# The last attention's pairs staged further apart: order of products and scores, mask, exponential and sums

## The chip, the cores and the metric

One core of a Trainium2 chip runs the kernel, as one program with five instruction queues. TensorE (PE in the profile) multiplies and transposes into PSUM, eight banks of 512 float32 columns on 128 partitions. VectorE (DVE), ScalarE (ACT) and GpSimd (POOL) compute, and SyncE (SP) starts transfers. Each engine works through its own queue in order, and they wait for each other by semaphores. The metric is the device time of one execution in microseconds (us), so lower is better. Before the change it is 1648.52 us, the median of three runs from 1646.42 to 1648.57.

## The reference

Four layers of cross attention and feed forward follow one another, on 32 sequences of 128 tokens of width 128, with 77 context rows of width 96. The change is in the attention of the last layer only:

```python
xn = layernorm(x, ln_x_g, ln_x_b)             # x: the context, 77 rows
ln = layernorm(latents, ln_l_g, ln_l_b)       # latents: the 128 tokens
q = ln @ Wq.T
kv = jnp.concatenate([xn @ Wkv.T, ln @ Wlkv.T], axis=1)
k, v = (kv[..., :INNER], kv[..., INNER:])
q, k, v = (split_heads(q), split_heads(k), split_heads(v))   # 2 heads of 64
qn = rmsnorm(q, qn_g) * SCALE
kn = rmsnorm(k, kn_g)
attn = jnp.einsum('bhid,bhjd->bhij', qn, kn)
attn = jnp.where(full_mask[:, None, None, :], attn, -jnp.finfo(attn.dtype).max)
attn = jax.nn.softmax(attn, axis=-1)
out = jnp.einsum('bhij,bhjd->bhid', attn, v)
return out @ Wo.T + bo
```

A head's query thus meets 205 keys: 77 from the context, which can be masked, and 128 from the tokens.

## The kernel before

The stage handles the 32 sequences as 16 pairs (`g3, N3 = 2, NB // 2`), and each engine has a function of its own (`attn3_pe`, `attn3_act`, `attn3_pool`, `attn3_dve`). `steps` calls `step(n, u)` for n = 0, 1, 2 and so on, with the middle steps in a hardware loop. The order of the statements inside `step` is therefore the order of the engine's queue, and `within(n, a, b)` says for which n a statement exists. A step deals with several pairs at once: statements guarded by `within(n, 1, ...)` belong to pair n-1, those by `within(n, 2, ...)` to pair n-2. The keys and values of the context (`kc`, `vc`) were computed in an earlier stage.

A pair passes these stations, with the lines of the kernel before:

- VectorE adds the rows that GpSimd fetched from memory (L1174) to the tokens, L1220, and takes mean and variance, L308, L311 and L1225 (`stats`). GpSimd raises the variance to the power -1/2, L1166. VectorE normalises, L330.
- TensorE transposes, L1056. ScalarE copies out and applies the gain, L1129. TensorE multiplies by the joined weights, L1081: this is "the product", 384 columns of query, key and value in banks 1 and 2.
- ScalarE squares query and key, L1134, and copies the value, L1138. VectorE sums the squares, L1262, L1264, GpSimd takes the power -1/2, L1191, VectorE multiplies, L1272.
- TensorE transposes query and key, L1049. ScalarE copies them, L1123 and L1124. TensorE forms the scores in banks 4 and 5, L1072.
- VectorE adds the mask, finds the maximum of each row and head and subtracts it, L1247 to L1257. ScalarE takes the exponential in place, L1150. VectorE sums, inverts and multiplies, L1282 to L1286.
- TensorE transposes the probabilities, L1090 and L1091, through bank 6, half a pair at a time; ScalarE copies them, L1144, L1145. TensorE multiplies by the values, L1101, L1103, ScalarE copies, L1154, and TensorE applies the output weights, L1062. VectorE adds the result and the bias, L1235 and L1238.

The waits `at_least` guard buffers: scores may not overwrite banks 4 and 5 before VectorE is done with them (`shift`), and the normalised tokens `xn` have one buffer. GpSimd takes rows three pairs ahead.

## Time and profile before

| | before |
|---|---|
| median of 3 runs | 1648.52 us (1646.42 to 1648.57) |
| the profiled execution | 1649.62 us, its span 1647.9 us |
| TensorE matmul busy | 1324.4 us, 80% |
| VectorE busy | 912.6 us, 55% |
| ScalarE busy | 688.4 us, 42% |
| GpSimd busy | 394.7 us, 24% |
| mean granted TensorE clock | 0.851 of full speed |

The span is counted from the first to the last instruction of one execution. A share of busy time is a mean over a dozen stages that have different limits, so it does not say what bounds the last attention. For that the rows are taken from its own stretch, which begins with the fetching of rows near 1341 us and ends with the last bias near 1555 us. The first scores start at 1361.99 us and the sixteenth at 1538.77 us. The granted clock is given as a share of full speed: 1.0 is the 2.4 GHz level and 0.5 the 1.2 GHz level, and a mean between them says how the stretch was divided. A row of TensorE may stand for several records of one matmul. Idle time in a row is put down to the engine that let the waiting one go.

### The profile page before, as it was taken

To read this page: it belongs to the slowest core of one execution; us is meant where nothing else is said; L and a number is where in the kernel's file an instruction comes from. 1 tells how busy PE (TensorE), PEld (TensorE's weight loads), DVE (VectorE), ACT (ScalarE), POOL (GpSimd) and SP (SyncE) were. 2 spreads that over 40 slices of the span, in tenths; PEclk is the share of its full clock that TensorE was granted. 3 is DMA by queue.
4 is the path that set the end of the run, shared out by engine and by line. 5 is a ranking of instruction groups with operands and counts; after the bars stand their busy time and mean duration, and the time that the engine had idled before them with its cause. 6 is when DMAs were issued, how large, how long until landed. Compare 5 with 4: busy or idle time off the path is not lost.

```text
span 1647.9 us, 26714 instructions
## 1 busy us (share of the span) xinstructions
PE 1324.4 (80%) x7807; PEld 1056.1 (64%) x7808; DVE 912.6 (55%) x2540; ACT 688.4 (42%) x1565; POOL 394.7 (24%) x561
## 2 busy tenths in 40 slices
PE   7999862639988999999987999775079956777588
PEld 6999751317768999999975666555046635565446
DVE  4888664310015777777774566576013337778643
ACT  4667521214435666666642343342023314444331
POOL 1111026750004333333210000112600024443210
PEclk9999956559998999999985899795579977778679
DMA  8100100133320000000021000000121100000001
GB/s 209 75 0 0 30 10 32 40 111 90 109 64 20 14 13 13 11 11 13 10 111 50 4 10 6 1 1 23 45 95 40 41 26 13 11 13 7 1 13 38
DMA packets 56611, 58.55 MB, mean 36 GB/s; under 512 B 12674, under 2 KB 46514, under 8 KB 55410
## 3 DMA queue, kind: packets, MB, share of 16 engines
q1 hardware_dynamic: 50411, 45.26, 9.1%
q0 software_dynamic: 6144, 12.60, 2.6%
q8 instruction: 30, 0.49, 0.1%
q14 instruction: 26, 0.21, 0.0%
HBM read 35.98 MB, written 21.86 MB: 35 GB/s over the span
## 4 chain that ended last, share of the span: by engine, by line
PE 67%; DVE 13%; POOL 8%; issue 6%; DMA 2%; ACT 2%; DVEq 1%; POOLq 1%; SPq 0%; ACTq 0%
PE bank L374 12%; PE bank L482 7%; PE bank L497 6%; POOL slots_x L1653 5%; PE bank L1474 5%; PE bank L1935 4%; PE bank L1817 4%; PE bank L1827 3%; PE bank L1482 3%; PE bank L523 3%; PE bank L509 3%; PE bank L1072 3%; PE bank L1953 2%; PE bank L1331 2%; DVE sb_X L2066 1%
## 5 line engine op out<-in xcount | busy, mean ns | idle before, releaser
L374 PE MATMUL bank<-sb_ctxT,sb_fold 96*128 (+1 forms) x1536 | 250.8, 299 | 9.6 <-POOLq L284 9.0
L374 PEld LDWEIGHTS bank<-sb_ctxT,sb_fold 96*128 96x128 f32 x1536 | 217.5, 194 | 10.7 <-POOLq L284 9.2
L482 PE MATMUL bank<-sb_work 128*128 128x128 f32 x960 | 136.0, 278 | 2.0 <-issue 1.8
L316 POOL TENSOR_TENSOR sb_ve<-sb_mv,sb_epss 128x1 f32<-128x1 f32 (+1 forms) x104 | 20.6, 198 | 470.8 <-DVE sb_mv L311 470.8
L482 PEld LDWEIGHTS bank<-sb_work 128*128 128x128 f32 x960 | 119.9, 191 | 4.8 <-issue 2.1
L578 ACT COPY sb_work<-bank 128x256 f32<-128x256 f32 (+1 forms) x160 | 78.2, 489 | 106.2 <-PE bank L509 103.5
L1482 PEld LDWEIGHTS bank<-sb_w,sb_hid 128*128 128x128 f32 x704 | 88.7, 192 | 40.2 <-issue 26.3
L1653 POOL DMA_INDIRECT slots_x<-sb_xall,sb_raw x96 | 93.1, 970 | 82.5 <-DVE sb_raw L1732 29.4
L1474 PE MATMUL bank<-sb_xall,sb_w 128*128 (+1 forms) x224 | 111.1, 615 | 2.1 <-DVE sb_X L2039 1.2
L2066 DVE SCALAR_TENSOR_TENSOR sb_X<-bank,sb_gates,sb_X 128x128 f32 (+1 forms) x256 | 82.4, 349 | 43.7 <-PE bank L1482 29.2
L673 DVE TENSOR_REDUCE sb_top<-bank 128x6 f32<-128x462 f32 (+1 forms) x160 | 85.7, 536 | 35.6 <-PE bank L497 35.6
L686 DVE TENSOR_REDUCE sb_tot<-sb_score 128x6 f32<-128x462 f32 (+1 forms) x160 | 80.9, 523 | 40.1 <-ACT sb_score L565 40.0
L2000 DVE TENSOR_TENSOR sb_hid<-bank,sb_hid 128x512 f32<-128x512 f32 x39 | 27.0, 691 | 134.3 <-ACT sb_hid L1976 134.3
L617 POOL DMA_INDIRECT sb_xall<-slots_y,sb_ga x64 | 89.6, 1399 | 37.7 <-POOL sb_ga L613 26.8
L1482 PE MATMUL bank<-sb_w,sb_hid 128*128 128x128 f32 x704 | 92.0, 278 | 5.1 <-ACT sb_hid L1522 4.2
L675 DVE TENSOR_TENSOR sb_score<-bank,sb_top 128x462 f32<-128x462 f32 (+1 forms) x160 | 86.8, 543 | 5.5
L565 ACT ACTIVATE sb_score<-sb_score 128x462 f32<-128x462 f32 (+1 forms) x160 | 84.2, 526 | 4.7 <-DVE sb_score L675 4.6
L1881 DVE TENSOR_TENSOR sb_silu<-bank,sb_work 128x512 f32<-128x512 f32 x16 | 11.1, 692 | 130.3 <-PE bank L1827 130.3
L394 ACT COPY sb_raw<-bank 128x308 f32<-128x308 f32 (+1 forms) x128 | 59.0, 467 | 54.5 <-PE bank L374 54.1
L587 ACT COPY sb_work<-bank 128x256 f32<-128x256 f32 (+1 forms) x160 | 80.2, 501 | 1.2 <-PE bank L523 1.2
L1935 PE MATMUL bank<-sb_raw,sb_xnT 128*128 x156 | 78.8, 629 | 1.6 <-ACT sb_xnT L1968 1.3
L523 PE MATMUL bank<-sb_ident,sb_score 128*128 128x128 f32 x480 | 79.0, 273 | 1.3 <-DVE sb_score L692 1.2
(249 smaller groups left out, 2759.3 us busy)
## 6 DMA issues: line engine op xcount, KB each, us to landing
slots_x<-sb_w SPq DMA_DIRECT2D x4, 1024.0 KB, 13.5
sb_w<-in_L_w SPq DMA_DIRECT2D x16, 256.0 KB, 3.0
sb_score<-slots_x SPq DMA_DIRECT2D x16, 256.0 KB, 2.7
slots_y<-sb_silu SPq DMA_DIRECT2D x16, 256.0 KB, 2.3
sb_raw<-in_L_w SPq DMA_DIRECT2D x1, 4096.0 KB, 14.5
sb_score<-slots_x SPq DMA_DIRECT2D x39, 64.0 KB, 1.8
slots_y<-sb_silu SPq DMA_DIRECT2D x39, 64.0 KB, 1.5
sb_fold<-in_L_w SPq DMA_DIRECT2D x1, 2048.0 KB, 19.2
```

The lines of the kernel that those rows point to most:

```text
L374: ins = pe.matmul(dst[:, 2 * i * S2:2 * (i + 1) * S2], fold_w[:, (h + i) * P:(h + i + 1) * P], ctxT[:, ds(first_seq * S2, 2 * S2)], start= ...
L482: ins = pe.matmul(bank[7][:, 0:D], probsT[:, i * P:(i + 1) * P], vals[:, i * P:(i + 1) * P], start=(i == 0), stop=(i == a.wide // P - 1))
L497: pe.matmul(bank[c][:, 0:k * S2], xnT[:, u, 0:P], keys(a, q)[:, u, h:h + k, :].rearrange("p h j -> p (h j)"), start=True, stop=True).then_ ...
L523: ins = pe.transpose(ring(a, "p", c)[:, i * P:(i + 1) * P], score[:, 1 - u, (first + i) * P:(first + i + 1) * P], ident[:, :])
L617: pool.indirect_dma_start(arrived[:, u, k, :], None, slots_y, bass.IndirectOffsetOnAxis(ap=slot_now[:, u, k:k + 1], axis=0))\
L673: dve.reduce_max(top[:, h:h + k], heads_of(bank[c][:, 0:k * S2]), AX.X).then_inc(s.top, 1)
L675: dve.tensor_tensor(heads_of(score[:, u, h * S2:(h + k) * S2]), heads_of(bank[c][:, 0:k * S2]), top[:, h:h + k].unsqueeze(2).to_broadcast( ...
L1474: ins = pe.matmul(up_bank(f, slot, half)[:, :], w1[:, p, o:o + P], xall[:, ds(g * G * P, G * P)], start=True, stop=True)
L1482: ins = pe.matmul(bank[6 + (1 - u)][:, i * D:(i + 1) * D], hid[:, 1 - u, c, i * P:(i + 1) * P], w2[:, p, c, :], start=(c == 0), stop=(c == ...
L1653: pool.indirect_dma_start(slots_x, bass.IndirectOffsetOnAxis(ap=slot_in[:, c:c + 1], axis=0), tokens[:, b, :], None).then_inc(loads.scatte ...
L1935: ins = pe.matmul(bank[1 + 2 * u + half][:, :], xnT[:, u, 0:P], up_w[:, ds(e * 2 + half, 1), :].rearrange("p a n -> p (a n)"), start=True, ...
L2066: ins = dve.scalar_tensor_tensor(out=x, in0=y[:, i, :], scalar=gate, in1=x, op0=ALU.mult, op1=ALU.add)
```

## The change

Eight separate PSUM tensors become one with eight banks, so that one VectorE instruction can reach over two banks. The names in the program change from `bank` to `banks`, the addresses do not.

In the order of the work, the product of pair n now stands ahead of the scores of pair n-1 on TensorE, and the input of pair n+1 is transposed a step earlier. The first half of the probabilities of pair n-2 is transposed ahead of the scores of pair n-1, the second half behind. Statistics run two pairs ahead and the fetching of rows four, and `xn` has two buffers.

In the softmax, the mask is added to the scores in PSUM by one instruction over both banks, one more finds all maxima, and one multiplies them by minus the scale. ScalarE takes the exponential straight from PSUM in four instructions, one for each row block and head, with the negated maximum as bias, and returns the four sums itself. The subtractions and VectorE's sum over 820 columns are gone. The exponential of pair n-2 opens ScalarE's step, and the inverse and the multiplication open VectorE's. VectorE normalises query and key with one instruction in place of two. The bias is added by GpSimd.

```diff
--- before.py
+++ after.py
-        bank = [ctx.enter_context(nc.psum_tensor(f"bank{i}", [P, BANK], F32)) for i in range(8)]
+        psum = ctx.enter_context(nc.psum_tensor("banks", [P, 8, BANK], F32))
+        bank = [psum[:, i, :] for i in range(8)]
...
+        sc_ps = psum[:, 4:6, 0:2 * KL].rearrange("p h (t j) -> p h t j", t=2)
+        qk_ps = psum[:, 1:3, 0:256].rearrange("p t (h d) -> p t h d", d=HD)
+        neg3, mx3 = top[:, 0:4], top[:, 4:8]
...
                 if within(n, 0, N3):
-                    pe.wait_ge(s.xn, n + 1)
...
+                    pe.wait_ge(s.xt_sb, n + 1)
+                    at_least(pe, s.v_sb, n)
...
-                        ins = pe.transpose(bank[0][:, i * P:(i + 1) * P], xn[:, i, :], ident[:, :])
...
+                        ins = pe.matmul(bank[1 + i][:, 0:384], xnT[:, u, i * P:(i + 1) * P], wl, start=True, stop=True)
+                    ins.then_inc(s.qkv_ps, 1)
+                if within(n, 0, N3 - 1):
+                    turn_input(n + 1, 1 - u)
...
+                if within(n, 2, N3 + 2):
+                    pe.wait_ge(s.probs, n - 1)
+                    turn_probs(n - 2, u, 0)
                 if within(n, 1, N3 + 1):
...
-                    at_least(pe, s.shift, n - 1)
+                    at_least(pe, s.ex, n - 1)
...
                     ins.then_inc(s.s_ps, 1)
-                if within(n, 0, N3):
...
-                    pe.wait_ge(s.xt_sb, n + 1)
...
-                        ins = pe.matmul(bank[1 + i][:, 0:384], xnT[:, u, i * P:(i + 1) * P], wl, start=True, stop=True)
-                    ins.then_inc(s.qkv_ps, 1)
...
+                    turn_probs(n - 2, u, 1)
...
                 u = q % 2
+                if within(n, 2, N3 + 2):
+                    act.wait_ge(s.shift, n - 1)
+                    at_least(act, s.pt_ps, 2 * (n - 3))
+                    for i in range(g3):
+                        for h in range(2):
+                            k = 2 * i + h
+                            ins = nc.scalar.activation(sc3[:, u, i, h, :], bank[4 + h][:, i * KL:(i + 1) * KL], ACT.Exp,
+                                                       bias=neg3[:, k:k + 1], scale=HD ** -0.5,
+                                                       accum_out=tot[:, k:k + 1])
+                    ins.then_inc(s.ex, 1)
...
-                    act.wait_ge(s.xt_ps, n + 1)
...
+                if within(n, 0, N3 - 1):
+                    copy_input(n + 1, 1 - u)
...
-                if within(n, 1, N3 + 1):
-                    act.wait_ge(s.shift, n)
-                    e = sc3[:, 1 - u, :, :, :].rearrange("p t h j -> p (t h j)")
-                    nc.scalar.activation(e, e, ACT.Exp, scale=HD ** -0.5).then_inc(s.ex, 1)
...
             rstds(0, 0)
             gather(2, 0)
+            rstds(1, 1)
+            gather(3, 1)
...
                 if within(n, 0, N3):
...
+                    pool.wait_ge(s.sr, n + 1)
+                    pool.tensor_tensor(sr2[:, :], sr[:, :], mhalf[:, 0:8], ALU.pow).then_inc(s.sr2, 1)
+                if within(n, 0, N3 - 2):
+                    rstds(n + 2, u)
...
-                if within(n, 0, N3 - 3):
-                    gather(n + 3, 1 - u)
...
+                if within(n, 3, N3 + 3):
...
+                    x = X[:, ds((n - 3) * g3, g3), :]
+                    pool.tensor_tensor(x, x, l3bo[:, :].unsqueeze(1).to_broadcast([P, g3, D]), ALU.add)\
+                        .then_inc(s.x, 1)
+                if within(n, 0, N3 - 4):
+                    gather(n + 4, u)
...
+            steps(pool, step, N3 + 3, 4, 7)
...
             stats(0, 0)
-            ln_apply(dve, s, 0, 0, g3, s.xt_ps)
+            stats(1, 1)
+            apply(0, 0)
+            apply(1, 1)
...
             def step(n, u):
+                if within(n, 2, N3 + 2):
+                    e = sc3[:, u, :, :, :].rearrange("p t h j -> p (t h) j")
+                    dve.wait_ge(s.ex, n - 1)
+                    dve.reciprocal(rec[:, 0:4], tot[:, 0:4]).then_inc(s.rec, 1)
+                    dve.wait_ge(s.rec, n - 1)
+                    dve.tensor_tensor(e, e, rec[:, 0:4].unsqueeze(2).to_broadcast([P, 4, KL]),
+                                      ALU.mult).then_inc(s.probs, 1)
+                if within(n, 0, N3):
+                    dve.wait_ge(s.sq, n + 1)
...
+                    dve.wait_ge(s.ss, n + 1)
+                    dve.tensor_scalar(sr[:, :], ss[:, :], 1.0 / HD, RMS_EPS ** 2, ALU.mult, ALU.max).then_inc(s.sr, 1)
...
                     dve.tensor_tensor(x, bank[7][:, 0:256].rearrange("p (t d) -> p t d", t=2), x, ALU.add)\
                        .then_inc(s.added, 1)
-                    dve.wait_ge(s.added, n - 2)
-                    dve.tensor_tensor(x, x, l3bo[:, :].unsqueeze(1).to_broadcast([P, g3, D]), ALU.add)\
-                       .then_inc(s.x, 1)
-                if within(n, 1, N3 + 1):
-                    mb = maskb[:, ds((n - 1) * g3 * S2, g3 * S2)].rearrange("p (t j) -> p t j", t=2)
-                    e = sc3[:, 1 - u, :, :, :]
...
-                        dve.tensor_tensor(e[:, :, h, 0:S2], sbank(h)[:, :, 0:S2], mb, ALU.add).then_inc(s.m2, 1)
-                        dve.reduce_max(ltop[:, :, h], sbank(h)[:, :, S2:KL], AX.X).then_inc(s.m3, 1)
-                    dve.wait_ge(s.m2, n * 2)
-                    dve.reduce_max(ctop, e[:, :, :, 0:S2], AX.X).then_inc(s.m3, 1)
-                    dve.wait_ge(s.m3, n * 3)
-                    dve.tensor_tensor(mx, ctop, ltop, ALU.max).then_inc(s.m4, 1)
...
-                    dve.tensor_tensor(e[:, :, :, 0:S2], e[:, :, :, 0:S2],
-                                      mx.unsqueeze(3).to_broadcast([P, 2, 2, S2]), ALU.subtract)
-                    for h in range(2):
-                        ins = dve.tensor_tensor(e[:, :, h, S2:KL], sbank(h)[:, :, S2:KL],
-                                                mx[:, :, h].unsqueeze(2).to_broadcast([P, 2, P]), ALU.subtract)
-                    ins.then_inc(s.shift, 1)
-                if within(n, 0, N3):
...
+                if within(n, 0, N3 - 2):
...
-                        ins = dve.tensor_tensor(
...
-                            bank[1 + i][:, 0:256].rearrange("p (h d) -> p h d", d=HD),
-                            sr2[:, 4 * i:4 * i + 4].unsqueeze(2).to_broadcast([P, 4, HD]), ALU.mult)
-                    ins.then_inc(s.qk, 1)
-                if within(n, 0, N3 - 1):
...
+                    dve.tensor_tensor(qkn[:, u, :].rearrange("p (t h d) -> p t h d", t=2, h=4), qk_ps,
+                                      sr2[:, :].rearrange("p (t h) -> p t h", t=2).unsqueeze(3)
+                                      .to_broadcast([P, 2, 4, HD]), ALU.mult).then_inc(s.qk, 1)
                 if within(n, 1, N3 + 1):
...
-                    et = e.rearrange("p t h j -> p (t h) j")
-                    dve.reduce_sum(tot[:, 0:4], et, AX.X).then_inc(s.tot, 1)
...
+                    mb = maskb[:, ds((n - 1) * g3 * S2, g3 * S2)].rearrange("p (t j) -> p t j", t=2)\
+                        .unsqueeze(1).to_broadcast([P, 2, 2, S2])
+                    dve.wait_ge(s.s_ps, n)
+                    dve.tensor_tensor(sc_ps[:, :, :, 0:S2], sc_ps[:, :, :, 0:S2], mb, ALU.add).then_inc(s.m2, 1)
+                    dve.wait_ge(s.m2, n)
+                    dve.reduce_max(mx3.rearrange("p (t h) -> p h t", t=2), sc_ps, AX.X).then_inc(s.m3, 1)
+                    dve.wait_ge(s.m3, n)
+                    dve.tensor_scalar(neg3, mx3, -HD ** -0.5, None, ALU.mult).then_inc(s.shift, 1)
+                if within(n, 0, N3 - 2):
+                    apply(n + 2, u)
```

TensorE, in the loop of the stage, kernel before (each row is an instruction form: line, operation, destination and sources, size and count):

```order
L1049 MATMUL bank<-sb_ident,sb_qkn 128x128 x4
L1053 REGISTER_ALU
L1056 MATMUL bank<-sb_ident,sb_xn 128x128 x2
L1060 REGISTER_ALU
L1062 MATMUL bank<-sb_l3w,sb_raw 128x128 x2
L1072 MATMUL bank<-sb_hid 128x205 x4
L1081 MATMUL bank<-sb_l3w,sb_xnT 128x384 x2
L48 REGISTER_ALU
L1090 MATMUL bank<-sb_ident,sb_raw 77x128
```

The same place after the change:

```order
L1069 MATMUL banks<-sb_ident,sb_qkn 128x128 x4
L1073 REGISTER_ALU
L1076 MATMUL banks<-sb_l3w,sb_xnT 128x384 x2
L1045 REGISTER_ALU
L1048 MATMUL banks<-sb_ident,sb_xn 128x128 x2
L1081 REGISTER_ALU
L1083 MATMUL banks<-sb_l3w,sb_raw 128x128 x2
L48 REGISTER_ALU
L1056 MATMUL banks<-sb_ident,sb_raw 77x128
L1057 MATMUL banks<-sb_ident,sb_raw 128x128
L1056 MATMUL banks<-sb_ident,sb_raw 77x128
L1057 MATMUL banks<-sb_ident,sb_raw 128x128
```

The product (384 columns) moved from behind the scores (205 columns) to right behind the transposes of query and key; the scores now stand behind the first four transposes of probabilities.

ScalarE, one step in front of the loop, before:

```order
L1123 ACTIVATE sb_hid<-bank,sb_l3g 64x256 x2
L1124 COPY sb_hid<-bank 128x2x128
L1129 ACTIVATE sb_xnT<-bank,sb_l3g 128x256
L1134 ACTIVATE sb_sq<-bank 128x256 x2
L1138 COPY sb_hid<-bank 128x128 x2
L1144 COPY sb_raw<-bank 77x256
L1145 COPY sb_raw<-bank 128x256
L1144 COPY sb_raw<-bank 77x256
L1145 COPY sb_raw<-bank 128x256
L1150 ACTIVATE sb_raw<-sb_raw 128x820
L1154 COPY sb_raw<-bank 128x256
```

and after (`sb_tot` holds the sums, `sb_top` the negated maxima):

```order
L1141 ACTIVATE sb_raw,sb_tot<-banks,sb_top 128x205 x4
L1150 ACTIVATE sb_hid<-banks,sb_l3g 64x256 x2
L1151 COPY sb_hid<-banks 128x2x128
L1157 ACTIVATE sb_sq<-banks 128x256 x2
L1161 COPY sb_hid<-banks 128x128 x2
L1128 ACTIVATE sb_xnT<-banks,sb_l3g 128x256
```

The exponential went from the end of the step to its head, in four pieces, so the squares of the next pair now stand behind it. On VectorE one whole step, after:

```order
L1275 RECIPROCAL sb_rec<-sb_tot 128x4
L1277 TENSOR_TENSOR sb_raw<-sb_raw,sb_rec 128x820
L1281 TENSOR_REDUCE sb_ss<-sb_sq 128x8
L1283 TENSOR_SCALAR sb_sr<-sb_ss 128x8
L1287 TENSOR_TENSOR sb_X<-banks,sb_X 128x256
L1249 SCALAR_TENSOR_TENSOR sb_X<-sb_raw,sb_gtop,sb_X 128x128 x2
L309 BN_STATS sb_bnst<-sb_X 128x6 x2
L312 BN_AGGR sb_mv<-sb_bnst 128x2 x2
L1254 TENSOR_SCALAR sb_ve<-sb_mv 128x2
L1295 TENSOR_TENSOR sb_qkn<-banks,sb_sr 128x512
L1302 TENSOR_TENSOR banks<-banks,sb_raw 128x2x2x77
L1304 TENSOR_REDUCE sb_top<-banks 128x2x2
```

The mask and the maxima now close the step, and the multiplication by the inverse sums (L1286 before, L1277 now) opens the next one.

## Rows read from the trace of the kernel before

**Rows 1.** Busy time by stretch: all of the stage, and its start.

```profile
core 0: us, PE busy (x) PEld busy (x) DVE busy (x) ACT busy (x) POOL busy (x), PEclk, DMA share, GB/s
1361.99:1538.77 176.78, 129.47 (x661) 99.81 (x661) 137.90 (x394) 77.44 (x206) 71.00 (x97) 0.79 0.04 10
...
1340.00:1360.00 20.00, 4.14 (x9) 2.02 (x10) 7.36 (x23) 1.55 (x5) 11.31 (x16) 0.52 0.08 20
```

**Rows 2.** Who waited for whom in the stage; total, times, longest.

```profile
ACT sb_sq L1134 <- PE bank L1081: 57.4, 15, 4.7
...
PE bank L1049 <- DVE sb_qkn L1272: 25.3, 15, 5.1
...
PE bank L1090 <- ACT sb_raw L1145: 16.3, 14, 1.2
```

**Rows 3.** Chain that ended last, one pair and the end; start, duration, what.

```profile
1456.53 3.12 PE bank L1072 x8
...
1459.80 0.32 DVE sb_raw L1247
...
1463.64 1.68 POOL sb_sr L1191
...
1544.90 0.90 ACT sb_raw L1150
```

**Rows 4.** Timeline of the stage's start; start, duration, engine, what.

```profile
1344.34 0.98 POOL L1174 DMA_INDIRECT sb_raw<-slots_y,sb_ga  x1 [0.30 <-issue]
...
1346.85 0.62 DVE L1220 SCALAR_TENSOR_TENSOR sb_X<-sb_raw,sb_gtop,sb_X 128x128 f32<-128x128 f32 x2 [4.69 <-DMA sb_raw<-slots_y,sb_ga]
...
1347.60 0.95 POOL L1174 DMA_INDIRECT sb_raw<-slots_y,sb_ga  x1 [0.31 <-issue]
...
1350.10 0.60 DVE L330 TENSOR_SCALAR sb_xn<-sb_X,sb_mv,sb_rstd 128x128 f32<-128x128 f32 x2 [1.18 <-POOL sb_rstd L1166]
...
1352.22 2.93 PE L1081 MATMUL bank<-sb_l3w,sb_xnT 128*128 128x384 f32 x4 [0.71 <-ACT sb_xnT L1129]
...
1359.44 1.12 PE L1049 MATMUL bank<-sb_ident,sb_qkn 128*128 128x128 f32 x4 [4.30 <-DVE sb_qkn L1272]
...
1361.99 3.04 PE L1072 MATMUL bank<-sb_hid 128*128 128x205 f32 x8 [1.00 <-ACT sb_hid L1124]
```

**Rows 5.** Timeline of one pair on ScalarE and VectorE.

```profile
1443.13 0.95 ACT L1123 ACTIVATE sb_hid<-bank,sb_l3g 64x256 f32<-64x256 f32 x2 [1.59 <-PE bank L1049]
...
1444.09 0.37 ACT L1124 COPY sb_hid<-bank 128x256 f32<-128x256 f32 x1
...
1448.59 0.66 ACT L1134 ACTIVATE sb_sq<-bank 128x256 f32<-128x256 f32 x2 [3.53 <-PE bank L1081]
...
1450.42 0.67 DVE L1262 TENSOR_REDUCE sb_ss<-sb_sq 128x8 f32<-128x512 f32 x1
...
1451.13 0.17 DVE L1264 TENSOR_SCALAR sb_sr<-sb_ss 128x8 f32<-128x8 f32 x1
...
1451.39 0.61 DVE L1220 SCALAR_TENSOR_TENSOR sb_X<-sb_raw,sb_gtop,sb_X 128x128 f32 x2
...
1453.18 0.76 DVE L1272 TENSOR_TENSOR sb_qkn<-bank,sb_sr 128x256 f32<-128x256 f32 x2
```

**Rows 6.** Groups by line and shape; busy us, mean ns of one, idle before.

```profile
L391 ACT ACTIVATE sb_raw<-bank,sb_ybias_n 128x462 f32<-128x462 f32 x16 | 10.4, 650 | 14.7 <-PE bank L374 14.7
...
L1134 ACT ACTIVATE sb_sq<-bank 128x256 f32<-128x256 f32 x32 | 10.5, 381 | 60.5 <-PE bank L1081 60.5
...
L578 ACT COPY sb_work<-bank 128x512 f32<-128x512 f32 x64 | 38.2, 597 | 68.8 <-PE bank L509 68.8
...
L578 ACT COPY sb_work<-bank 128x256 f32<-128x256 f32 x64 | 24.6, 385 | 4.3 <-PE bank L509 1.6
...
L675 DVE TENSOR_TENSOR sb_score<-bank,sb_top 128x308 f32<-128x308 f32 x96 | 45.9, 478 | 3.3
...
L1282 DVE TENSOR_REDUCE sb_tot<-sb_raw 128x4 f32<-128x820 f32 x16 | 15.9, 994 | 1.0 <-ACT sb_raw L1150 1.0
```

76 lines of the change are left out of this document (31 added, 45 removed).

## Prediction

> **What bounds the kernel now.** I first read the page's shares of busy time, which point at TensorE for the whole kernel but say nothing of one stage. Then I read the busy time of the last attention alone. From the first scores to the sixteenth pass 176.78 us, so 15 pairs take 11.79 us each. In them TensorE is busy 129.47 us, VectorE 137.90, ScalarE 77.44 and GpSimd 71.00, which is 8.63, 9.19, 5.16 and 4.73 us a pair [rows 1]. No engine is full, so the pair's time is a loop that goes from engine to engine. The waits show where it closes: TensorE waits 25.3 us for VectorE's normalised query and key (L1272), 1.7 us a pair, and 16.3 us for the copies of probabilities, 1.1 a pair; ScalarE waits 57.4 us for the product, although it needs little time itself [rows 2]. The chain of waits then gives the order of the loop. Scores take 3.12 us, VectorE starts on them at 1459.80, and GpSimd's power starts at 1463.64 [rows 3]. So 3.8 us of mask, maxima, subtraction and sum of squares stand between the scores and the power, though the squares need nothing of the softmax. The power takes 1.68 us, and only then come query and key, their transposes and copies, and the next scores. The product of the next pair stands behind those scores on TensorE, so its squares can't be early either.
>
> **The loop after the change.** The product moves ahead of the scores, and the softmax of a pair is spread over two steps. I looked for the new loop in the order of the queues. ScalarE's step opens with the exponential of pair n-2, then copies query and key of n-1, then squares n. VectorE needs the squares for its sum, then adds the output, takes statistics, normalises query and key, and only then handles mask and maxima of pair n-1; these release the next exponential. Everything in that ring is in series, and one turn is one pair. Its terms:
>
> - Four exponentials from PSUM with a bias from memory. An instruction of this kind over 462 columns takes 0.650 us, and a column costs (597 - 385)/256 = 0.828 ns, so 205 columns take 0.650 - 257 x 0.000828 = 0.437 us. Two squares, each 0.381 long, are done in 0.66, so each follower saves 0.10 [rows 5, 6]. That is 0.437 + 3 x 0.337 = 1.45 us. What it costs to give back a sum is in no row. The bounds are nothing and a further short instruction each, for which the fixed part of a copy, 0.385 - 256 x 0.000828 = 0.17 us, is the nearest. I take the upper one, since a sum must be written somewhere after the last column: 4 x 0.17 = 0.68. The term is 2.13.
> - Copies of query and key: from 1443.13 to 1444.46, 1.33. Squares: 0.66 [rows 5].
> - VectorE: sum of squares to its scaling 0.71, and 0.26 until the next instruction [rows 5]. Adding the output, 256 columns, half of the 0.76 for two such plus a handover: 0.45. Statistics from 1451.39 to 1453.18: 1.79. Query and key in one instruction of 512 columns: at most the 0.76 of the two [rows 5].
> - Mask over 308 columns: 0.48, as for a subtraction out of PSUM of that size. Here the result goes back to PSUM, which no row shows. I bound it by the 0.32 that half the columns take [rows 3] and by 0.96, as if reading and writing came one after the other, and stay at the nearest row, 0.48. Maxima over 820 columns: 0.99, as the sum of that size [rows 6]. Negation of four numbers: 0.17 as for the scaling [rows 5].
> - Five handovers between engines and instructions of 0.03: 0.15.
>
> The sum is 2.13 + 1.33 + 0.66 + 0.71 + 0.26 + 0.45 + 1.79 + 0.76 + 0.48 + 0.99 + 0.17 + 0.15 = 9.88 us a pair.
>
> **What it hides.** GpSimd's power, 1.68 [rows 3], now runs beside adding and statistics, 2.24, and has 0.5 to spare. The multiplication by the inverse sums, about 1.2 with the inverse, runs while ScalarE copies and squares, 1.99. The normalising of tokens runs under the exponentials. A second ring goes through the scores: exponentials 2.13, inverse and multiplication 1.2, four transposes 1.12, scores 3.12, mask to negation 1.7 and handovers: about 9.5 even at the slowest speed that the rows show [rows 3, 4]. It stays just below the first. ScalarE's load becomes 5.16 - 0.90 + 2.13 = 6.4 us, GpSimd's 4.7 plus 0.4 for the bias, both well below 9.88. Rows are fetched a pair earlier than before, so the fetch stays hidden; two more fetches in front of the loop lie beside the first product.
>
> **The beginning and the end.** Statistics of pair 1 now stand before pair 0 is normalised. The rows of pair 0 were used 1.53 us after their last request (1345.32 to 1346.85), so those of pair 1, requested until 1348.55, come at 1350.08, statistics last until 1351.87, and pair 0 is normalised 1.8 us later than the 1350.10 of before. Then the first scores, which followed the transposes after 2.55 us, now follow after 1.12, the product at this slow speed 2.93, and a transpose of about 0.5: 2.0 us later [rows 4]. Together 3.8 us, of which I take 3.5, since ScalarE's copies run meanwhile. At the end, the last pair's mask and maxima shrink from three to 1.7 us, the exponential grows from 0.90 to 2.13 [rows 3] and the sum of 0.99 goes [rows 6]: 1.0 us less with handovers.
>
> **The sum.** 15 x 9.88 = 148.2, against 176.8: 28.6 less. With 3.5 more and 1.0 less it is 26.1 less. The profiled execution took 1649.62 us, so 1623.5, and it lies 1.1 above the median of the runs: 1622.4, say 1622 us.
>
> **Where the Trainium skill speaks.** The exponential's rows above give 0.437 us for one. "ScalarE: Activation LUTs", section on what ACT_TABLE_LOAD costs, puts an instruction with a bias from memory at about 280 ns plus 0.833 ns a column, with followers overlapping by 93 ns, so four would take 1.52 us. By that alone, with nothing for the sums, a pair would take 9.27 and the kernel some 9 us less than I forecast, which is my first rival.
>
> The addition of the bias on GpSimd is new, and copies there took 0.42 us in the trace. "SBUF — State Buffer", section "Who interferes with whom", says that a VectorE instruction with two SBUF inputs contends with a GpSimd instruction that reads SBUF. If each such addition held VectorE's multiplication up by its whole length, that would be 0.4 us a pair, or 6 in all; in the order above the addition falls beside mask and maxima, which read PSUM, so I leave it out of the sum.
>
> **The rivals.**
>
> Free sums. ScalarE returns the sums at no cost. For it: nothing in the rows says that they cost. Against: the result must be written separately for each of four. Then a pair is 0.68 shorter, 9.20, and the kernel 10.2 us faster than forecast: 1612.
>
> TensorE takes over. Its work of 8.63 us a pair was done at a granted clock of 0.79 [rows 1], which is 8.63 x 0.79 = 6.82 us at full clock. Add the 1.1 us in which it waits for copies of probabilities, which the new order shortens but does not remove. At the same clock this ring takes 9.73, hardly less than my 9.88, so a lower clock would make TensorE the bound. At 0.70 it is 6.82/0.70 + 1.1 = 10.84: 15 x 10.84 = 162.6, 14.2 less, with 2.5 for the beginning and the end 11.7 less: 1637. For it: two rings so close disturb each other. Against: TensorE is busy a larger share of the time than before, and its clock in the stage's idle start was 0.52 against 0.79 in the loop [rows 1], so more work has gone with a higher clock.
>
> No change. The same ring at a clock of 0.65, or exponentials of almost 1 us each, gives 11.62 us a pair, and the beginning eats the rest: 1648. This is also what would come if the new order did not separate the squares from the softmax after all, because the exponentials hold them up in ScalarE's queue as long as VectorE did.
>
> Slower. The clock falls to 0.60, as TensorE now waits for the probabilities in front of the scores and starts each burst at the low level. Then 6.82/0.60 + 1.1 = 12.47 us a pair, 10.3 more in all, plus 2.5: 1661. It decides from a clock of 0.65 downwards. Against it stands the same pair of rows as above.
>
> **Chances.** My forecast, a pair between 9.5 and 10.4 us, 53 in 100 (1616 to 1631); free sums 13; TensorE takes over 21; no change 6; slower 7. The first three are faster by more than 0.2%, which is 3.3 us and about what a measurement of this kernel can tell from no change: 87 faster, 6 the same, 7 slower. The range that should hold the time 8 times in 10 takes in free sums with the cheaper mask and most of the TensorE case: 1609 to 1641.
>
> **What the changed kernel's profile would show.** From the first scores to the sixteenth about 148 us. ScalarE's exponentials near 0.44 us each, with something of 0.17 behind each; if that is missing, the first rival holds. VectorE's wait for the squares small and steady in each step, and none of GpSimd's power. TensorE's wait for VectorE in front of the scores' transposes, not in front of those of query and key. If TensorE waits nowhere long and its clock is below 0.75, it has become the bound. If first scores start before 1363 us, my beginning is wrong. The forecast as a whole is wrong if the pair takes more than 10.4 us or if stages outside this attention move by more than a microsecond.

## The result, and the profile after

The changed kernel takes 1610.69 us, the median of four runs (1609.93 to 1611.50). The kernel before, run beside it on the same chip, takes 1647.47 (1645.57 to 1648.57). The ratio is 0.9778, with a 95% interval from 0.9761 to 0.9795: 2.2% faster. The forecast was 1622 with a range from 1609 to 1641, so the time lies inside the range, but near its fast end. The time of a pair lies outside the band that the forecast gave it: 8.98 us, where 9.5 to 10.4 was said. The profiled execution of the changed kernel took 1611.05 us, its span is 1609.1 against 1647.9 before.

The stage again, busy time by stretch. The first row is the beginning, from the widening of the mask to the first scores. The second is the loop of 15 pairs and answers [rows 1]. The third goes from the sixteenth scores to the first instruction of the next stage.

```profile
core 0: us, PE busy (x) PEld busy (x) DVE busy (x) ACT busy (x) POOL busy (x), PEclk, DMA share, GB/s
1339.53:1363.76 24.23, 7.91 (x18) 4.49 (x19) 9.15 (x31) 3.51 (x10) 16.57 (x23) 0.50 0.10 25
1363.76:1498.49 134.73, 101.20 (x659) 76.53 (x659) 95.79 (x251) 87.99 (x310) 78.81 (x105) 0.94 0.05 12
1498.49:1516.64 18.15, 9.96 (x61) 7.73 (x60) 3.62 (x7) 5.07 (x18) 1.60 (x3) 0.69 0.00 1
```

The loop takes 134.73 us, 8.98 a pair, where it took 176.78, or 11.79 a pair [rows 1]. VectorE's load falls from 9.19 us a pair to 6.39, ScalarE's rises from 5.16 to 5.87. TensorE has the same matmuls to do, but its busy time falls from 8.63 us a pair to 6.75, because its granted clock in the loop is 0.94 and not 0.79.

Who waits for whom in the loop (total, times, longest), to be read beside [rows 2]:

```profile
PE banks L1056 <- DVE sb_raw L1277: 25.2, 15, 3.5
DVE sb_rec L1275 <- ACT sb_raw L1141: 21.1, 15, 2.2
...
ACT sb_raw L1141 <- DVE sb_top L1306: 16.6, 11, 2.9
...
DVE sb_ss L1281 <- ACT sb_sq L1157: 10.8, 15, 3.8
```

Of ScalarE's 57.4 us of waiting for the product 1.2 are left, and of TensorE's 25.3 for the normalised query and key 4.1 are left. TensorE now waits 1.7 us a pair for VectorE's multiplication of the probabilities (L1277), ScalarE waits for the negated maxima (L1306) in 11 of the 15 turns, and VectorE waits 0.7 us a pair for the squares. Those last two are the handovers of the ring that was forecast.

One turn of that ring, from the timeline (start, duration, engine, what, and in brackets the idle time before and its releaser):

```profile
1432.01 0.43 ACT L1141 ACTIVATE sb_raw<-banks,sb_top 128x205 f32<-128x205 f32 x1 [1.35 <-DVE sb_top L1306]
1432.34 0.19 ACT L1141 ACTIVATION_READ_ACCUMULATOR sb_raw<-banks,sb_top 128x1 f32 x1
1432.43 0.42 ACT L1141 ACTIVATE sb_raw<-banks,sb_top 128x205 f32<-128x205 f32 x1
...
1433.65 0.95 ACT L1150 ACTIVATE sb_hid<-banks,sb_l3g 64x256 f32<-64x256 f32 x2
...
1434.88 0.67 ACT L1157 ACTIVATE sb_sq<-banks 128x256 f32<-128x256 f32 x2
...
1435.58 0.69 DVE L1281 TENSOR_REDUCE sb_ss<-sb_sq 128x8 f32<-128x512 f32 x1 [0.55 <-ACT sb_sq L1157]
1435.65 2.90 PE L1095 MATMUL banks<-sb_hid 128*128 128x205 f32 x8
...
1436.43 0.42 DVE L1287 TENSOR_TENSOR sb_X<-banks,sb_X 128x256 f32 x1
...
1438.56 0.69 DVE L1295 TENSOR_TENSOR sb_qkn<-banks,sb_sr 128x512 f32<-128x512 f32 x1
...
1439.17 0.48 DVE L1302 TENSOR_TENSOR banks<-banks,sb_raw 128x308 f32<-128x308 f32 x1
...
1439.68 1.01 DVE L1304 TENSOR_REDUCE sb_top<-banks 128x4 f32<-128x820 f32 x1
...
1440.32 0.40 PE L1110 MATMUL banks<-sb_raw,sb_hid 128*64 128x128 f32 x4
...
1440.72 0.17 DVE L1306 TENSOR_SCALAR sb_top<-sb_top 128x4 f32<-128x4 f32 x1
1440.77 0.37 ACT L1174 COPY sb_raw<-banks 128x256 f32<-128x256 f32 x1 [0.78 <-PE banks L1110]
...
1441.04 0.44 ACT L1141 ACTIVATE sb_raw<-banks,sb_top 128x205 f32<-128x205 f32 x1
```

From the first exponential at 1432.01 to that of the next pair at 1441.04 are 9.03 us. The turn before it (1423.0 to 1432.01) is as long. The scores of this pair (L1095) run at the lower of the clock's two levels, 2.90 us, and end at 1438.55, 0.6 before the mask starts. In the turn before they took 1.55 and had 1.85 to spare. So the second ring, through the scores to the mask, has slack at either level, but little at the low one.

There is a third way round, which has none in the slow turns. Behind the scores TensorE transposes the second half of the probabilities and multiplies by the values (L1110), and ScalarE copies that product (L1174) just ahead of the next exponential in its queue. In the turn above the negated maxima are ready at 1440.89, but the exponential starts at 1441.04, behind the copy of 1440.77. In the turn before, the copy starts at 1430.28 and ScalarE then idles 1.35 us. The eight scores ran at the low level, in 2.73 to 2.94 us, in four of the 15 turns. In exactly these four the exponential follows the copy without idling, and in three of them it starts 0.15 to 0.38 us after the negation has ended, where 0.03 to 0.11 is usual. At the low level the two ways round are thus equally long within 0.4 us. In the other turns the forecast's ring sets the pair's time; in the first two and the last, where a part of VectorE's adding and statistics is missing, it goes through GpSimd's power instead.

### The profile page after: what moved, and what is told of

Its sections match the earlier page's. It is cut to its first block, busy times and chain, and to the rows that moved or that the text cites. A ratio compares the mean times of both kernels' runs of the same rounds, so it can differ in the third digit from the quotient of the medians.

```text
span 1609.1 us, 26695 instructions
## 1 busy us (share of the span) xinstructions
PE 1296.7 (81%) x7807; PEld 1033.0 (64%) x7808; DVE 868.6 (54%) x2396; ACT 700.6 (44%) x1677; POOL 408.4 (25%) x577
## 4 chain that ended last, share of the span: by engine, by line
PE 65%; DVE 12%; POOL 8%; issue 6%; ACT 4%; DMA 2%; DVEq 1%; POOLq 1%; SPq 0%; ACTq 0%
PE banks L375 13%; PE banks L483 7%; PE banks L498 6%; POOL slots_x L1674 5%; PE banks L1495 5%; PE banks L1956 4%; PE banks L1838 4%; PE banks L1848 4%; PE banks L1503 4%; PE banks L524 3%; PE banks L510 3%; PE banks L1974 2%; PE banks L1352 2%; ACT sb_raw L1141 1%; DVE sb_X L2087 1%
## 5 line engine op out<-in xcount | busy, mean ns | idle before, releaser
L375 PE MATMUL banks<-sb_ctxT,sb_fold 96*128 (+1 forms) x1536 | 250.3, 299 | 9.6 <-POOLq L285 9.0
L375 PEld LDWEIGHTS banks<-sb_ctxT,sb_fold 96*128 96x128 f32 x1536 | 217.0, 194 | 10.7 <-POOLq L285 9.2
L483 PE MATMUL banks<-sb_work 128*128 128x128 f32 x960 | 136.0, 278 | 2.0 <-issue 1.8
L579 ACT COPY sb_work<-banks 128x256 f32<-128x256 f32 (+1 forms) x160 | 78.2, 489 | 106.2 <-PE banks L510 103.5
L483 PEld LDWEIGHTS banks<-sb_work 128*128 128x128 f32 x960 | 119.9, 191 | 4.8 <-issue 2.1
L1503 PEld LDWEIGHTS banks<-sb_w,sb_hid 128*128 128x128 f32 x704 | 88.7, 192 | 40.3 <-issue 26.3
L1495 PE MATMUL banks<-sb_xall,sb_w 128*128 (+1 forms) x224 | 111.5, 617 | 2.1 <-DVE sb_X L2060 1.2
L674 DVE TENSOR_REDUCE sb_top<-banks 128x6 f32<-128x462 f32 (+1 forms) x160 | 85.7, 535 | 35.1 <-PE banks L498 35.0
L1503 PE MATMUL banks<-sb_w,sb_hid 128*128 128x128 f32 x704 | 92.0, 278 | 5.2 <-ACT sb_hid L1543 4.2
L676 DVE TENSOR_TENSOR sb_score<-banks,sb_top 128x462 f32<-128x462 f32 (+1 forms) x160 | 86.8, 543 | 5.5
L588 ACT COPY sb_work<-banks 128x256 f32<-128x256 f32 (+1 forms) x160 | 80.1, 501 | 1.2 <-PE banks L524 1.2
## 6 DMA issues: line engine op xcount, KB each, us to landing
slots_x<-sb_w SPq DMA_DIRECT2D x4, 1024.0 KB, 13.5
```

Source lines behind the costliest of these rows:

```text
L375: ins = pe.matmul(dst[:, 2 * i * S2:2 * (i + 1) * S2], fold_w[:, (h + i) * P:(h + i + 1) * P], ctxT[:, ds(first_seq * S2, 2 * S2)], start= ...
L483: ins = pe.matmul(bank[7][:, 0:D], probsT[:, i * P:(i + 1) * P], vals[:, i * P:(i + 1) * P], start=(i == 0), stop=(i == a.wide // P - 1))
L674: dve.reduce_max(top[:, h:h + k], heads_of(bank[c][:, 0:k * S2]), AX.X).then_inc(s.top, 1)
L676: dve.tensor_tensor(heads_of(score[:, u, h * S2:(h + k) * S2]), heads_of(bank[c][:, 0:k * S2]), top[:, h:h + k].unsqueeze(2).to_broadcast( ...
L1495: ins = pe.matmul(up_bank(f, slot, half)[:, :], w1[:, p, o:o + P], xall[:, ds(g * G * P, G * P)], start=True, stop=True)
L1503: ins = pe.matmul(bank[6 + (1 - u)][:, i * D:(i + 1) * D], hid[:, 1 - u, c, i * P:(i + 1) * P], w2[:, p, c, :], start=(c == 0), stop=(c == ...
```

## The experiments

Two questions had to be settled: which part of the change gives the gain, and whether the ring that the trace shows really sets the pair's time. All ratios are against the kernel before, run beside each.

**The product behind the scores again** (in the changed kernel, nothing else moved; the block that moves is the product of the next pair, the one it passes the scores):

```diff
-                if within(n, 0, N3):
-                    pe.wait_ge(s.xt_sb, n + 1)
-                    ...
                 if within(n, 1, N3 + 1):
                     ...
+                if within(n, 0, N3):
+                    pe.wait_ge(s.xt_sb, n + 1)
+                    ...
```

> The changed kernel with one edit undone: the product of pair n stands behind the scores of pair n-1 again. Theory of the ring (a pair's time is the series ScalarE exponentials, copies, squares, VectorE sum of squares to negation, 8.98 us): the squares now wait for multiplication, transposes, scores and product, so one turn is 1.64 exponentials + 0.15 + 1.35 multiplication + 0.5 transposes + 1.6 scores + 1.45 product + 6.2 from squares to the next exponentials = 12.9 us, 15 x 3.9 = 59 us more: about 1670 us, slower than the kernel before. Rival (the shorter softmax is the gain, the order matters little because TensorE is not the bound): below 1625 us.

Measured: 1694.29 us, ratio 1.0279 (1.0257 to 1.0302). The direction is right, and the size was too small (about 1670 was expected). Its loop in one row, and its chain of waits through one turn (start, duration, what):

```profile
1368.20:1588.50 220.30, 148.53 (x662) 112.20 (x663) 95.69 (x251) 89.82 (x310) 79.32 (x107) 0.70 0.03 8
```

```profile
1454.29 1.02 DVE sb_raw L1277
...
1456.56 2.73 PE banks L1089 x8
1459.30 2.44 PE banks L1096 x4
1462.04 0.39 ACT sb_sq L1157
1462.45 0.70 DVE sb_ss L1281
```

The two rings have become one: multiplication of the probabilities, scores (L1089), product (L1096), squares, VectorE's half, and round again, 14.7 us a pair. On top TensorE's clock falls to 0.70, which makes the two TensorE pieces of the ring longer still. The expectation had 1.6 and 1.45 us for the scores and the product, which take 2.73 and 2.44 in the chain above.

**The product ahead of the scores, alone** (in the kernel before, the same two blocks):

```diff
+                if within(n, 0, N3):
+                    pe.wait_ge(s.xt_sb, n + 1)
+                    ...
                 if within(n, 1, N3 + 1):
                     ...
-                if within(n, 0, N3):
-                    ...
```

> The kernel before with one part of the change alone: the product of pair n ahead of the scores of pair n-1. Theory of rings: in the kernel before the ring goes scores, mask and subtraction, sum of squares, power, normalising, transposes, copies, scores; the product is not in it, and ahead of the scores it delays them by what it sticks out beyond the wait for the key copies, 1.3 to 2.5 us a pair: 1667 to 1685 us. Rival (the early product by itself is a gain, since ScalarE waited 57 us for it): below 1640 us.

Measured: 1692.86 us, ratio 1.0272 (1.0250 to 1.0294), slower as expected, but by more than the 1667 to 1685 that it allowed. The loop's row and its chain:

```profile
1365.30:1583.40 218.10, 141.82 (x658) 104.61 (x656) 138.12 (x394) 78.55 (x205) 70.12 (x96) 0.73 0.03 8
```

```profile
1451.26 2.93 PE bank L1071 x4
1454.18 2.75 PE bank L1080 x8
1457.08 0.32 DVE sb_raw L1247
...
1460.05 0.60 DVE sb_ss L1262
...
1463.61 0.85 PE bank L1049 x4
```

VectorE still handles the scores ahead of the squares, so the product only delays the scores: 2.93 us are added to a chain that contains everything else. So neither the product's new place nor the rest of the change is worth anything without the other. Against the kernel before, the product ahead of the scores by itself is 2.7% slower, and everything but that move is 2.8% slower.

**The old softmax in the new order** (mask, maxima and subtraction on VectorE into memory, one exponential over all 820 columns, sums on VectorE):

```diff
-                    dve.tensor_tensor(sc_ps[:, :, :, 0:S2], ..., mb, ALU.add)
-                    dve.reduce_max(..., sc_ps, AX.X); dve.tensor_scalar(neg3, mx3, -HD ** -0.5, ...)
+                    (the nine instructions of before, L1247 to L1257)
-                    four nc.scalar.activation(..., bias=neg3[:, k:k + 1], accum_out=tot[:, k:k + 1])
+                    nc.scalar.activation(e, e, ACT.Exp, scale=HD ** -0.5)
+                    dve.reduce_sum(tot[:, 0:4], e, AX.X)
```

> The changed kernel with the softmax of before in the new order: mask, maxima and subtraction in nine VectorE instructions, one exponential of 820 columns in place, sums on VectorE. Theory of the ring: from the mask to the exponential 3.1 us in place of 1.9, exponential 0.9 in place of 1.64, and VectorE's sum, inverse and multiplication (2.4) now end later than copies and squares (1.9); about 10.0 us a pair, 15 us more: 1626 us. Rival (the softmax is the gain): within 5 us of the kernel before.

Measured: 1624.76 us, ratio 0.9862 (0.9840 to 0.9884), as expected. The order, the spreading and the smaller parts of the change give about 22 of the 37 us, the cheaper softmax on top of them the other 14 to 15.

**The sums on VectorE again:**

```diff
-                                                       bias=neg3[:, k:k + 1], scale=HD ** -0.5,
-                                                       accum_out=tot[:, k:k + 1])
+                                                       bias=neg3[:, k:k + 1], scale=HD ** -0.5)
...
+                    dve.reduce_sum(tot[:, 0:4], e, AX.X).then_inc(s.tot, 1)
+                    dve.wait_ge(s.tot, n - 1)
```

> The changed kernel with the sums of the exponentials on VectorE again (one reduction of 820 columns), the four exponentials without a sum. Theory of the ring: the exponentials lose 4 x 0.07 = 0.28 us, but sum, inverse and multiplication (2.4) now end 0.5 later than copies and squares (1.9) and hold VectorE: 0.2 us more a pair, 3 to 4 us: 1614 us. Rival (the second ring, through probabilities and scores, is as long): 0.8 us more a pair, 12 us: 1622 us or more.

Measured: 1617.64 us, ratio 0.9826 (0.9809 to 0.9842), 7 us more than with ScalarE's sums. That lies between the two expected values and decides for neither. In its trace the loop, from the first scores at 1363.49 to the sixteenth at 1502.36, takes 138.87 us, 0.28 a pair more, although ScalarE's readouts are gone: VectorE's 0.99 for the sum is only partly hidden. The end of the stage is 2.1 us longer.

**No sums at all.** The same edit without the reduction: the division uses whatever stands in the tile, so the normalisation of the probabilities is left out of what is computed.

> The changed kernel without the sums of the exponentials; the inverse is taken of old numbers, so this part of the computation is left out. It prices the reading of the sum. Theory (a reading of 0.206 us overlaps its neighbours and adds only 0.07): 0.28 us less a pair, 1606 to 1607 us. Rival 1 (each costs its full 0.2 us): 12 us less, 1598 us. Rival 2 (it costs nothing): 1611 us.

Measured: 1605.78 us, ratio 0.9756 (0.9739 to 0.9772). By the medians the sums of ScalarE cost 4.9 us in all, 0.33 a pair; the intervals of the two ratios overlap, so the total alone is weak evidence. The profiled execution is the fastest of the four, 1600.59 us, and TensorE was granted 1.00 in its loop, so its loop (128.43 us) is not a fair comparison. What does not hang on TensorE's clock is ScalarE's spacing: four exponentials take 1.28 us to the next instruction, from 1428.42 to 1429.70, and not 1.64:

```profile
1428.42 1.40 ACT L1141 ACTIVATE sb_raw<-banks,sb_top 128x205 f32<-128x205 f32 x4 [1.49 <-DVE sb_top L1305]
1429.70 0.95 ACT L1149 ACTIVATE sb_hid<-banks,sb_l3g 64x256 f32<-64x256 f32 x2
```

**The bias addition on VectorE again:**

```diff
+                    dve.wait_ge(s.added, n - 2)
+                    dve.tensor_tensor(x, x, l3bo[:, :].unsqueeze(1).to_broadcast([P, g3, D]), ALU.add)
...
-                    pool.tensor_tensor(x, x, l3bo[:, :].unsqueeze(1).to_broadcast([P, g3, D]), ALU.add)
```

> The changed kernel with the bias added by VectorE as before instead of by GpSimd. Theory of the ring: 0.42 us more in every turn, 6.3 us, and 2.4 us less at the end, where the next stage no longer waits for GpSimd to drain: 1614 to 1615 us. Rival (VectorE has slack in the loop): only the end's 2.4 us shows, 1608 us.

Measured: 1611.78 us, ratio 0.9783 (0.9762 to 0.9805), not to be told from the changed kernel and below the 1614 to 1615 that was expected. Both effects are there, with other sizes. The addition lengthens the ring (adding to statistics takes 0.81 us and not 0.35), and the loop by 4.6 us (139.32), where 6.3 was expected. The end is 3.9 us shorter (14.28 against 18.15), where 2.4 was expected. The move to GpSimd is worth nothing as it stands.

**The squares ahead of the copies of query and key.** If the ring is right, the 1.23 us of the copies (the block that waits for `qkt_ps`) should leave it:

```diff
+                if within(n, 0, N3):
+                    act.wait_ge(s.qkv_ps, n + 1)
+                    ...
                 if within(n, 1, N3 + 1):
                     act.wait_ge(s.qkt_ps, n)
                     ...
                 if within(n, 0, N3):
-                    act.wait_ge(s.qkv_ps, n + 1)
-                    ...
```

> The changed kernel with one more move: on ScalarE the squares of pair n stand ahead of the copies of query and key of pair n-1. Theory of the ring: the copies (1.23) leave the ring, but VectorE's multiplication, which ends 1.5 after the exponentials, now comes last in place of the squares, which ended at 1.93: 0.4 us less a pair, 6 us: 1604 to 1605 us. Rival (the ring through the scores is as long): the key copies come 0.67 later and nothing is gained or something lost, 1610 us or more.

Measured: 1604.00 us, ratio 0.9744 (0.9727 to 0.9760), as expected: 6.7 us less. In its trace the loop is 125.81 us, 0.59 a pair shorter and not the expected 0.4. The beginning is 1.5 us longer (25.72), since the first scores now wait for key copies that stand behind the squares.

**The bias of the last two pairs on VectorE** (the last two lines are the guard of GpSimd's addition):

```diff
+                    if isinstance(n, int) and n >= N3 + 1:
+                        dve.tensor_tensor(x, x, l3bo..., ALU.add)
...
-                if within(n, 3, N3 + 3):
+                if within(n, 3, N3 + 1):
```

> The changed kernel with the bias of the last two pairs added by VectorE, the others by GpSimd. Theory (the next stage waits for GpSimd, which ends its stage only after the last bias): 2 to 2.5 us less, 1608 to 1609 us. Rival (the wait has another cause, such as the barrier itself): no change, 1610 to 1611 us.

Measured: 1608.14 us, ratio 0.9772 (0.9749 to 0.9795). Its interval overlaps that of the changed kernel, so the total alone doesn't show a gain. Its trace does show that the wait at the end is gone (below): the stage's loop is the same, 134.64 us, and its end 14.18 us and not 18.15.

**Both of these together:**

> The changed kernel with the squares ahead of the key copies and the bias of the last two pairs on VectorE. Both theories: the two gains measured one by one add up, 1604.0 less 2 to 2.5: 1601 to 1602 us.

Measured: 1600.21 us, ratio 0.9722 (0.9707 to 0.9737), 10.5 us below the changed kernel and the fastest of all. Why the squares give 0.59 us a pair (its loop is 125.87 us) and not the 1.23 that left the ring stands in its timeline:

```profile
1429.68 0.67 ACT L1149 ACTIVATE sb_sq<-banks 128x256 f32<-128x256 f32 x2
...
1430.05 1.01 DVE L1278 TENSOR_TENSOR sb_raw<-sb_raw,sb_rec 128x820 f32<-128x820 f32 x1
...
1430.98 0.68 DVE L1282 TENSOR_REDUCE sb_ss<-sb_sq 128x8 f32<-128x512 f32 x1
```

The squares are ready at 1430.35, but their sum stands on VectorE behind the multiplication of the probabilities, which ends at 1431.06. The ring now goes through that.

**Both, with the sum of squares ahead of the multiplication, and the statistics of the next pair behind the negation on VectorE and late on GpSimd:**

> The changed kernel with three more moves: squares ahead of the key copies on ScalarE; on VectorE the sum of squares ahead of the multiplication and the statistics behind the negation, beside the exponentials; the bias of the last two pairs on VectorE. Theory of the ring: exponentials 1.64 + 0.15, squares 0.7, sum and scaling 0.85, multiplication 1.25, adding 0.35 with 0.2 of waiting for GpSimd's power, normalising to exponentials 2.4 give 7.6 us; GpSimd's own work of about 7.7 and the probabilities, which come 0.8 later, then bind as well: 7.9 to 8.4 us a pair, 9 to 16 us less, and 2 less at the end: 1593 to 1600 us. Rival (TensorE and the ring through the scores bind first, since probabilities and keys both come later): 1602 us or more, not better than squares first alone.

Measured: 1633.11 us, ratio 0.9912 (0.9897 to 0.9927). A miss, by over 30 us. The timeline of GpSimd and VectorE shows what was overlooked:

```profile
1427.83 0.70 POOL L1189 TENSOR_TENSOR sb_rstd<-sb_ve,sb_mhalf 128x2 f32<-128x2 f32 x1 [3.37 <-DVE sb_ve L1255]
...
1429.50 1.03 POOL L1197 DMA_INDIRECT sb_raw<-slots_y,sb_ga  x1 [0.82 <-POOL sb_ga L1194]
...
1429.80 0.17 DVE L1277 TENSOR_SCALAR sb_sr<-sb_ss 128x8 f32<-128x8 f32 x1
...
1430.83 1.08 POOL L1197 DMA_INDIRECT sb_raw<-slots_y,sb_ga  x1 [0.30 <-issue]
...
1432.21 1.68 POOL L1219 TENSOR_TENSOR sb_sr<-sb_sr,sb_mhalf 128x8 f32<-128x8 f32 x1
...
1433.92 0.69 DVE L1298 TENSOR_TENSOR sb_qkn<-banks,sb_sr 128x512 f32<-128x512 f32 x1 [2.49 <-POOL sb_sr L1219]
```

The sum of squares is early, at 1429.80, but GpSimd takes its power only at 1432.21. Ahead of the power in its queue stand the late statistics, for which it waited 3.37 us, and the two fetches behind them. VectorE then waits 2.49 us for the power. Over the 15 turns of the loop these waits add up to 30.9 us, and the loop is 33.3 us longer than with the two moves alone (159.12 against 125.87). I had moved a wait ahead of something that others need and had counted only the instruction.

**Half of the probabilities transposed twice**, which makes longer only the ways through TensorE (four more transposes of 0.11 to 0.21 each):

```diff
-            def turn_probs(m, u, i):
+            def turn_probs(m, u, i, times=1):
...
-                for h in range(2):
+                for h in list(range(2)) * times:
...
-                    turn_probs(n - 2, u, 0)
+                    turn_probs(n - 2, u, 0, 2)
```

> The changed kernel with the first half of each pair's probabilities transposed twice, so TensorE works 0.43 us (full clock) to 0.85 us (half clock) more a pair, inside the ring through the scores. Theory (that ring has slack: the scores end 1.85 us before VectorE starts on them at full clock and 0.6 before at half clock): at most 0.25 us more in the slow pairs, 0 to 2 us, 1611 to 1613 us. Rival (TensorE's ring is the bound of the changed kernel): 0.43 to 0.85 us a pair, 7 to 13 us more, 1618 us or more.

Measured: 1614.66 us, ratio 0.9797 (0.9784 to 0.9811), 4 us more than the changed kernel. That is between the two expected values (at most 1613, or 1618 and more), and the intervals overlap. The trace shows where time is lost. Of the 0.43 to 0.85 us added to a pair 0.12 arrive in the loop (136.51 us), the end is 2.0 us longer, and all of the loss is in the turns whose scores run at the low level. From one pair's first exponential to the next such a turn takes 9.47 to 9.68 us, and any other at most 9.03, as before. One of the long turns ends like this:

```profile
1398.28 0.17 DVE L1306 TENSOR_SCALAR sb_top<-sb_top 128x4 f32<-128x4 f32 x1
...
1398.65 0.37 ACT L1174 COPY sb_raw<-banks 128x256 f32<-128x256 f32 x1 [0.78 <-PE banks L1110]
...
1398.92 0.44 ACT L1141 ACTIVATE sb_raw<-banks,sb_top 128x205 f32<-128x205 f32 x1
```

The negated maxima are ready at 1398.45, but the exponential starts 0.47 later, behind the copy of the product with the values. So it is the third way round that binds there.

## Why the prediction came out as it did

**The main ring was right.** The predicted ring is the one in the trace, in the same order, its handovers carry the waits, and taking the copies out of it shortens the pair. Its terms can be laid beside each other for the turn from 1432.01 to 1441.04:

| term | predicted | measured, start to start |
|---|---|---|
| four exponentials with sums | 2.13 | 1.64 |
| copies of query and key | 1.33 | 1.23 |
| squares | 0.66 | 0.70 |
| sum of squares to scaling, and on | 0.71 + 0.26 | 0.72 + 0.13 |
| adding the output | 0.45 | 0.35 |
| statistics | 1.79 | 1.78 |
| normalising query and key | 0.76 | 0.61 |
| mask in PSUM | 0.48 | 0.51 |
| maxima | 0.99 | 1.04 |
| negation, and five handovers | 0.17 + 0.15 | 0.32 |
| sum | 9.88 | 9.03 |

In the last measured term 0.1 us is the hold-up by the copy L1174. The second ring the forecast put just below the first, but only as far as the mask. It left out the branch through the second half of the probabilities, the values and their copy into ScalarE's queue. That branch is what ties with the main ring in the four slow turns.

**The step that missed most** is the first term: 0.49 of the 0.85 us a turn. Its two parts, from the groups of the loop by line and shape (busy us, mean ns of one):

```profile
L1141 ACT ACTIVATE sb_raw<-banks,sb_top 128x205 f32<-128x205 f32 x60 | 25.1, 433 | 16.6 <-DVE sb_top L1306 16.6
...
L1141 ACT ACTIVATION_READ_ACCUMULATOR sb_raw<-banks,sb_top 128x1 f32 x60 | 12.3, 205 | 0.0
```

The exponential takes 433 ns where 437 was forecast, and there is a second short instruction that reads the sum, 205 ns where 170 was taken. Both durations were about right. The mistake was to add them up. The readout starts 0.33 us after its exponential, before that ends, and the next exponential 0.09 after the readout starts: 0.41 from one exponential to the next, where the sum had 0.337 + 0.17 = 0.51. Without the readouts it is 1.28 for four, or 0.32. So a sum adds 0.09 us a piece. For four that is 0.36 in place of 0.68, and the exponentials themselves are 1.28 in place of 1.45. By "ScalarE: Activation LUTs" of the Trainium skill, as the prediction took it, four without sums end after 1.52 us; the trace without sums has 1.40. The smaller misses are of the same kind: the copies, the handover to the adding, the adding and the normalising of query and key each overlap their neighbour by 0.1 to 0.15 us. In 15 pairs the loop comes out 13.5 us shorter than forecast (134.7 against 148.2).

**Operations that no row had shown** were priced well from their nearest rows. The mask written back to PSUM takes 0.48 us (0.48 in the sum), the maxima over 820 columns 1.01 (0.99).

**"Free sums", 1612, is where the time landed, but not why.** The sums are not free: they add 0.36 us to every turn, and leaving them out gives a median 4.9 us lower. A cost of half the estimate and some overlap elsewhere add up to the number that this rival had, which is a coincidence. The forecast's own case, a pair between 9.5 and 10.4 us, did not come; that the range held the time owes as much to its width.

**"TensorE takes over"** fell, and with it "no change" and "slower". The first and the last needed a lower clock, and "no change" that or exponentials of almost 1 us. (By its own terms its pair at a clock of 0.65 is 11.59 us and not 11.62; nothing hangs on it.) The granted clock of the loop rose from 0.79 to 0.94. The argument against the rivals, that a larger busy share goes with a higher clock, had the direction for this pair of kernels (75% busy against 73%), but the runs do not bear it out. With the old softmax in the new order TensorE was busy 70% of the loop, less than before, at a clock of 0.91. And the rivals were closer than that sounds. With the product behind the scores the loop ran at 0.70, with the product ahead but the softmax unspread at 0.73, with TensorE busy 67% and 65% of the time; both ended at about 1693. So an order with a low clock and a slow kernel lay one moved block away. What makes the clock fall no run here isolates.

**The beginning** was right: three microseconds later by its own start where 3.5 was forecast. The mask was widened at 1339.53 and the first scores start at 1363.76, 24.23 later, against 21.28 before (1340.71 to 1361.99). The forecast also said that it would be wrong if the first scores started ahead of 1363; they start 0.76 after.

**The end** was wrong: 1.4 us more instead of 1.0 less. From the sixteenth scores to the next stage are 18.15 us, against 16.73 before (1538.77 to 1555.50). The last rows of the timeline:

```profile
1512.68 0.42 DVE L1287 TENSOR_TENSOR sb_X<-banks,sb_X 128x256 f32<-128x256 f32 x1 [5.98 <-PE banks L1083]
1513.19 0.72 POOL L1228 TENSOR_TENSOR sb_X<-sb_X,sb_l3bo 128x256 f32<-128x256 f32 x1 [5.68 <-DVE sb_X L1287]
1516.64 0.56 DVE L2038 TENSOR_SCALAR sb_w<-sb_raw 128x768 f32<-128x768 int32 x1 [3.54 <-POOLq L285]
```

The stage now ends on GpSimd, with the bias of the last pair, and the next stage starts 2.73 us after that has ended. With VectorE doing it in the last two pairs:

```profile
1512.79 0.42 DVE L1291 TENSOR_TENSOR sb_X<-sb_X,sb_l3bo 128x256 f32<-128x256 f32 x1
...
1513.43 0.56 DVE L2042 TENSOR_SCALAR sb_w<-sb_raw 128x768 f32<-128x768 int32 x1 [0.22 <-DVEq L285]
```

There it starts 0.22 us after. That accounts for more than the 2.4 us by which the end missed. The sum had priced the bias on GpSimd as load inside the loop, not as the last instruction of the stage.

**The balance** of the spans: earlier stages 1.2 less, the loop 42.1 less, the beginning 3.0 and the end 1.4 more, 38.8 less in all with what rounding leaves. The 1.2 in the earlier stages are more than the microsecond that the prediction allowed other stages, so by its letter this sign of being wrong has come. It is not evidence of an effect of the change, though. In the traces of the experiments, which leave the earlier stages as they are, the widening of the mask starts anywhere between 1337.39 and 1344.14, so 1.2 lies within what executions differ by. Against the forecast the loop is 13.5 less, the beginning 0.5 less, the end 2.4 more and the earlier stages 1.2 less: 12.8 (the profiled execution is 12.4 below the forecast's 1623.5 for it, the median 11.7 below the forecast).

## What to carry to other kernels

Where a chain crosses several engines, take each term from the start of one instruction to the start of the next one in a row of the same pattern, not from durations; in the sum here the overlaps made 9% of a turn. A reordering on one engine must be judged with the order on the engines behind it: the product's move alone lost 2.7%, the rest without it 2.8%, together they gained 2.2%. And when work is moved to another engine, look at the last turn too, and at every instruction queued behind a wait that moves: the one cost 2.7 us at the end, the other 30 us in an experiment. And follow every branch of a ring to its end: the one through the values was missed, and it ties in the slow turns.
